# Two projections at other places in the turn of a pair of heads

### What is the reference?

```python
qkv = layernorm(x) @ W_attn.T + b_attn
q, k, v = split_heads(qkv)                       # 4 x 16 x 512 x 64
att = where(causal, q @ k.T / sqrt(64), -inf)
S = relu(att[:, 0]) without column 0 and the diagonal
FF = cumsum(shift_down(S))                       # over the rows
att = att - FF                                   # for all heads
keep = the 102 - 1 smallest FF of a row (fewer at the top) and the diagonal
y = softmax(where(keep, att, -inf)) @ v
x = x + y @ W_proj.T + b_proj
x = x + cross_attention(layernorm(x), ctx)       # 4 heads, 32 keys
x = x + moe_ffn(layernorm(x))                    # 8 experts, the best one
```

### What does the change do?

The projection of the queries stands between the first score step and the transposes of head B, and that of the keys between the values and the third score step. The waits that guard bank 7 are moved accordingly, and ScalarE's program takes the two copies, and the last exponentials of a turn, in the new order.

```diff
-            exps(0, *FIRST_ORDER[0:6])
+            exps(0, *FIRST_ORDER)
...
             for p in range(PAIRS_ALL):
                 b, n = divmod(2 * p, H)
-                exps(p, (1, 0), (1, 1))
-                for m in range(4):
-                    probT_evac(p, m)
+                probT_evac(p, 0)
+                probT_evac(p, 1)
+                if part_of(2 * p) < PARTS:
+                    qk_part(part_of(2 * p))
+                probT_evac(p, 2)
+                probT_evac(p, 3)
                 inv_evac(p)
                 probT_evac(p, 4)
                 if p + 1 < PAIRS_ALL:
-                    exps(p + 1, ORDER[0])
-                if part_of(2 * p) < PARTS:
-                    qk_part(part_of(2 * p))
-                if p + 1 < PAIRS_ALL:
-                    exps(p + 1, *ORDER[1:4])
+                    exps(p + 1, *ORDER[0:4])
...
                 if part_of(2 * p + 1) < PARTS:
                     qk_part(part_of(2 * p + 1))
                 if p + 1 < PAIRS_ALL:
-                    exps(p + 1, *ORDER[4:6])
+                    exps(p + 1, *ORDER[4:8])
...
             def spread_inverse(p):
                 pe.wait_ge(cols_ready, p + 1)
-                if p:
-                    pe.wait_ge(v_read, min(p + NT, GROUPS))
+                if part_of(2 * p) < PARTS:
+                    pe.wait_ge(qk_read, part_of(2 * p) + 1)
+                else:
+                    pe.wait_ge(v_read, GROUPS)
...
                 transpose_probs(p, 0)
                 if ahead:
                     scores(p + 1, 0)
+                if part_of(2 * p) < PARTS:
+                    if p:
+                        pe.wait_ge(v_read, min(p + NT, GROUPS))
+                    project(part_of(2 * p))
                 transpose_probs(p, 1)
                 if ahead:
                     scores(p + 1, 1)
                 spread_inverse(p)
                 transpose_rest(p)
                 if n == 0 and b:
                     attention_rows(b - 1)
-                if part_of(2 * p) < PARTS:
-                    pe.wait_ge(ib_read, p + 1)
-                    project(part_of(2 * p))
                 if 2 * p >= LAST and n in SIDE_TURNS:
                     pe.wait_ge(tr_read, 5 * p + 4)
                     side_step(n)
                 values(p)
+                if part_of(2 * p + 1) < PARTS:
+                    pe.wait_ge(ib_read, p + 1)
+                    project(part_of(2 * p + 1))
                 if ahead:
                     scores(p + 1, 2)
-                if part_of(2 * p + 1) < PARTS:
-                    pe.wait_ge(qk_read, part_of(2 * p) + 1)
-                    project(part_of(2 * p + 1))
```

### What does the profiler show before the change?

How to read it: one execution, slowest core, us unless ns; L and a number is a source line. 1 busy time by engine, 2 the same in 40 slices (tenths; PEclk the granted TensorE clock), 3 DMA queues, 4 the chain that set the end, 5 groups by cost and what they waited for, 6 DMA issues and landing times. The chain is left out here.

```text
span 654.5 us, 11111 instructions
## 1 busy us (share of the span) xinstructions
PE 579.3 (89%) x3348; PEld 376.1 (57%) x3348; DVE 481.3 (74%) x1695; ACT 360.8 (55%) x921; POOL 220.0 (34%) x308
## 2 busy tenths in 40 slices
PE   2998389999989999889999989888869999999994
PEld 0655255556555555555555555555545777777774
DVE  4899989897589988678999645656673847657552
ACT  2455557877767777767777877565652131130201
POOL 3266436453323343323333335322432210201100
PEclk9999689999989999999999999889898999999998
DMA  8100000000000000000000000000000000000000
GB/s 310 49 2 1 2 0 2 2 1 2 2 1 1 2 2 1 1 2 2 0 2 1 2 1 1 2 1 1 2 1 0 2 1 1 17 0 16 1 16 17
DMA packets 4424, 7.55 MB, mean 12 GB/s; under 512 B 601, under 2 KB 3193, under 8 KB 4114
## 3 DMA queue, kind: packets, MB, share of 16 engines
q1 hardware_dynamic: 4370, 6.90, 3.1%
HBM read 5.85 MB, written 1.05 MB: 11 GB/s over the span
## 5 line engine op out<-in xcount | busy, mean ns | idle before, releaser
L625 ACT ACTIVATE prob<-neg,low 128x384 f32<-128x384 f32 (+3 forms) x256 | 141.5, 558 | 9.4 <-DVE low L1271 9.4
L851 PE MATMUL bank<-ident,prob 128*128 128x128 f32 x640 | 93.8, 288 | 20.0 <-DVE low L1271 9.5
L402 POOL CAST qkh<-qk 128x512 fp32r<-128x512 f32 x64 | 39.7, 621 | 184.0 <-ACT qk L585 184.0
L630 ACT COPY probT<-bank 128x512 f32<-128x512 f32 x160 | 87.6, 587 | 23.0 <-PE bank L851 23.0
L851 PEld LDWEIGHTS bank<-ident,prob 128*128 128x128 f32 x640 | 74.2, 147 | 45.2 <-issue 19.4
L1233 DVE MATCH_REPLACE8 work<-best,work 128x131 f32<-128x131 f32 (+1 forms) x208 | 97.6, 480 | 0.0
L1225 DVE MAX8 best<-work 128x8 f32<-128x131 f32 (+1 forms) x208 | 89.0, 484 | 0.7
L384 POOL TENSOR_TENSOR qkl<-qk,qkh 128x512 fp32r<-128x512 f32 x64 | 82.4, 1288 | 12.1 <-POOLq L354 11.8
L828 PE MATMUL bank<-probT,VP 128*64 128x128 f32 (+3 forms) x512 | 77.7, 446 | 0.0
L816 PE MATMUL bank<-qkh 64*128 64x512 f32 (+3 forms) x256 | 51.8, 401 | 21.0 <-DVE low L1271 13.1
L1271 DVE CUSTOM_DVE_ANT_0 neg<-bank,room 128x512 f32<-128x512 f32 (+3 forms) x128 | 56.0, 485 | 9.4 <-PE bank L816 9.3
(11 more groups left out here) (200 smaller groups left out, 1133.0 us busy)
## 6 DMA issues: line engine op xcount, KB each, us to landing
w<-in_w SPq DMA_DIRECT2D x1, 2048.0 KB
x<-in_x SPq DMA_DIRECT2D x4, 256.0 KB, 6.1
w_in<-in_w_in SPq DMA_DIRECT2D x1, 1024.0 KB, 5.7
out<-bias SPq DMA_DIRECT2D x4, 256.0 KB, 2.3
w_proj<-in_w_proj SPq DMA_DIRECT2D x1, 512.0 KB
w_in<-in_w_v SPq DMA_DIRECT2D x1, 512.0 KB
w<-in_w SPq DMA_DIRECT2D x1, 256.0 KB
xwq<-in_xwq SPq DMA_DIRECT2D x1, 64.0 KB
```

The source lines that it names most:

```text
L402: own(nc.gpsimd.tensor_copy(qkh[i][:, part, :], qk[:, part, :]))
L625: activation(tile(prob[h], t), tile(neg[h], t), ACT.Exp, scale=-1.0, bias=low[h][:, t:t + 1], accum_out=total[:, t, h:h + 1]).then_inc(exp ...
L630: copy(probT[:, m, :], bank[4 if m % 2 else 3][:, :]).then_inc(tr_read, 1)
L851: ins = nc.tensor.transpose(to[:, first + (t - k) * P:first + (t - k + 1) * P], prob[h][:, QOFF[t] + k * P:QOFF[t] + (k + 1) * P], ident[: ...
```

### How long did it take before?

| | |
|---|---|
| time, median of 3 | 655.45 us (653.18 to 656.43) |
| profiled execution, its own time | 656.34 us |
| span of its profile | 654.5 us |
| granted TensorE clock, mean | 0.966 |
| TensorE busy | 579.3 us, 89% |
| VectorE busy | 481.3 us, 74% |
| ScalarE busy | 360.8 us, 55% |
| GpSimd busy | 220.0 us, 34% |
| of the stretch 260 to 360 us: TensorE, VectorE, ScalarE | 92.53, 83.97, 74.07 us |

### Did it help?

Faster: a run takes 3.1% less time than it did.

| | before | after |
|---|---|---|
| time, median of 4 | 654.63 us | 634.88 us (632.07 to 637.61) |
| ratio, 95% interval | | 0.969 (0.966 to 0.972) |
| profiled execution, its own time | 656.34 us | 637.61 us |
| span of its profile | 654.5 us | 634.8 us |
| loop, first to last output projection | 406.6 us | 386.0 us |

A forecast was written before the change was run, and what follows sets the result against it. The prediction took TensorE as the loop's bound: 14.4 us of vanishing waits plus half of 10.9 us made about 20 us, less 5 us given back, a net 14 to 15 us, so 641 us, range 632 to 651 us.

The forecast's parts named there:

- TensorE is the bound and only its waits can change.: Loop over pairs: TensorE, busy 92.53 of 100 us, is the bound; no instruction changes, only what it waits for.
- Three small waits vanish, 14.4 us: Loop, 110 to 460 us: TensorE's waits for GpSimd's split and ScalarE's copies of inverses and transposed probabilities nearly vanish, 14.4 us.
- The queries' projection in front takes half of the 10.9 us of waits for the minima.: Second score step: 1 us of projection in front takes half off TensorE's 10.9 us of waits for VectorE's minima.
- The third step's chain comes about 0.8 us closer to the next transposes and gives 5 us back.: Third score step to head A's transposes: 0.8 of 2.56 us goes; exponentials sometimes don't fit, mainly with pruning, costing 5 us.

### Why the time fell, and where the forecast was right and wrong

The cause is the move of the queries' projection. With it alone the kernel took 631.5 us, ratio 0.965 (0.962 to 0.968); with both moves it took 634.9 us, 0.969 (0.966 to 0.972); with the keys' move alone it took 667.4 us, 1.018 (1.015 to 1.020). ScalarE's new order of exponentials, put alone into the kernel before, left 654.6 us.

The queries' move saves in two ways, and a run tells them apart. Before, the queries' projection followed the spread inverses through the same PSUM bank, and TensorE stood still until ScalarE had copied these out. With the projection moved but that wait put back ahead of the values, the kernel took 640.7 us, ratio 0.979 (0.974 to 0.983). By the medians the wait is worth 9.2 us, by the ratios 1.3%, about 5 to 12 us, of the 23.6 us that the queries' move saves; in the traces it lengthens a turn by 0.3 us, about 8 us in 26 turns.

The rest, about 14 us, goes with the projection's new place: about 1 us of work that needs nothing now runs while ScalarE copies head A's transposed probabilities and VectorE makes the minima. With the queries' move alone, TensorE's waits for those copies went from 3.4 us to nothing and those for the minima from 13.1 to 7.7 us. That is 3.4 + 5.4 = 8.8 us of the 14, if each microsecond of wait was one of time; that is not shown, and with ScalarE's new order alone the first of the two fell to 0.8 us at nearly the same time. A part shows in no row of waits: an ordinary turn, with no wait but those for the inverses and the split, took 11.97 us before and 11.77 us with the projection moved and the wait kept. Why is open, and no run splits the remainder further.

The clock can be only a small part. The mean granted clock of the profiled runs was 0.966 before and 0.977 with the queries' move alone. But the kernel before, in the four runs beside it that also had a mean granted clock of 0.975, took 654.8 to 656.1 us, and the queries' move alone in a run at 0.975 took 634.3 us.

In an ordinary turn an earlier spread of the inverses does as much: with nothing else changed such a turn took 11.46 us, against 11.47 us with the queries' move. But the spread, put ahead of the second score step, then waited 18.8 us in all in the turns where VectorE is late, and the kernel took 649.0 us. The queries' projection needs nothing from VectorE, and so it showed no such wait in that place.

Point by point:

- *TensorE is the bound and only its waits can change.* That held in the main where the change pays, though 0.2 us of an ordinary turn went without a row of waits. And TensorE is not all that bounds the loop: with the keys moved, VectorE bounds the turns with pruning (below).
- *Three small waits vanish, 14.4 us: 5.4 for the split, 5.6 for the inverses, 3.4 for the copied probabilities.* They did vanish: for the split of the keys 5.8 us, for the inverses 6.1 us, for the copied probabilities 3.4 us over the whole loop. But the term was built from rows of waits. The wait for the inverses shows as 0.24 us in a turn; from the start of the last transposes to the start of the next matmuls it costs 0.31 us (0.84 against 0.53 us) with the values behind it, about 8 us in 26 turns; with the spread moved earlier it is 0.43 us (0.84 against 0.41 us) with the queries' projection behind it, as in the kernel before. And the run with the wait put back says 9.2 us (about 5 to 12) where the sum had 5.6 us. From the wait for the split no net gain is shown: the move that took it away made the kernel slower when done alone, and on top of the queries' move it took the time from 631.5 to 634.3 us, with intervals that overlap.
- *The queries' projection in front takes half of the 10.9 us of waits for the minima.* This step failed. Those waits went only from 13.1 to 12.0 us over the loop. The queries' projection does take 5.4 us off them when moved alone. But the forecast counted what came into the stretch from the third score step to the next second step, and what left it, the keys' projection, only as far as head A's transposes. With the keys' move alone these waits rose to 21.7 us; with both moves one projection has come and one has gone.
- *The third step's chain comes about 0.8 us closer to the next transposes and gives 5 us back.* It came 0.97 us closer (1.87 for 2.84 us), but the give-back was put at the wrong place. The exponentials did fit: no row shows head A's transposes waiting for them. What the keys' move costs is at the second step, one hand-off further on.

That hand-off can be read in a turn with pruning of the changed kernel. VectorE's rows, and TensorE's second step behind them (timeline):

```profile
203.46 0.29 DVE L1273 CUSTOM_DVE_ANT_0 neg<-bank,room 128x128 f32<-128x128 f32 x1 [0.40 <-PE bank L815]
...
206.44 1.68 DVE L1227 MAX8 best<-work 128x8 f32<-128x131 f32 x4
208.03 0.18 DVE L1280 RECIPROCAL inv<-total 128x8 f32<-128x8 f32 x1
208.13 0.64 DVE L1273 CUSTOM_DVE_ANT_0 neg<-bank,room 128x512 f32<-128x512 f32 x1
208.70 0.08 DVE L1273 DVE_READ_ACCUMULATOR2_ANT low<- 128x1 f32 x1
```

```profile
208.84 0.44 PE L815 MATMUL bank<-qkh 64*128 64x384 f32 x2
```

The first bias of a third step starts at 203.46 us, the four biases, a round of the search, the inverses and the first bias of the next pair follow without a gap, and the first minimum is out at 208.78 us: 5.3 us that VectorE needs, and TensorE's second step starts 0.06 us later. Here the two engines are level, and this turn, 11.32 us, has next to no room left on either. From the start of the last matmuls of the third step to the second step TensorE took 6.03 us before and 6.75 us with the queries' move alone, each time without a wait for VectorE. With both moves it takes 5.70 us, VectorE's 5.3 us and a hand-off on either side, and with the keys' move alone the same 5.70 us include 0.81 us of waits.

At the turn of a sequence VectorE fills the next search and has more to do. There the kernel before and the changed one show (second score step, timeline):

```profile
188.82 0.44 PE L816 MATMUL bank<-qkh 64*128 64x384 f32 x2 [2.31 <-DVE low L1271]
```

```profile
184.25 0.69 PE L815 MATMUL bank<-qkh 64*128 64x384 f32 x2 [3.59 <-DVE low L1273]
```

The changed kernel comes to this point with less waiting behind it and so waits longer here: of all that the small waits gave, these turns return a part. The two turns of this kind took 16.73 and 17.91 us, against 16.35 us each before and 14.19 and 15.67 us with the queries' move alone. Of the 2.5 us between 16.73 and 14.19, 1.5 us lie behind the wait: from the second step to the values it took 3.7 us at a mean granted clock of 0.55 with both moves, and 2.2 us at 1.00 with the queries' move alone. On the other side, with both moves most turns with pruning are 11.32 us long, against 11.35 to 11.91 us with the queries' move alone. Over the first 24 turns of the loop the two cancel: 285.6 us with both moves, 286.5 us with the queries' move alone. The other seven, where steps of the next block are mixed in, took 100.4 and 96.2 us in these two traces, and 98.4 us with both moves and the old order of exponentials; how much of that is the keys' move is open.

The forecast of 641 us thus had the direction and the first mechanism, and was 6 us short. By moves, it gave the queries' move 5.6 + 3.4 + 5.45, about 14.5 us, where that move alone saved 23.6 us; and it gave the keys' move 5.4 us less 5 us, about 0.4 us, where that move on top of the queries' saved nothing and may have cost about 3 us. So part of the closeness is luck: the queries' terms were too small, and the keys' move, if it cost anything, made up some of that.

### What carries over to other kernels?

Before work is moved on an engine, write down the stretches between its hand-offs to other engines, and for each what enters and what leaves: two moves that each look free can cancel, and one that removes a wait can open a larger one at the next hand-off. Size a wait by the time from the start of the work ahead of it to the start of the work behind it, with and without the wait; here the row of waits showed 0.24 us of 0.31 us. When a change is made of two moves, time each alone: here one gave the whole gain.

### What did the runs show of the hardware?

In the changed kernel, at the turn of a sequence, TensorE stood 3.59 us waiting for VectorE's minima, and the matmuls behind that wait ran at half the clock. The stretch views of the changed kernel, for the wait, the 2.95 us behind it and the values that follow (start:end, length, busy us of each engine, granted clock, DMA share, GB/s):

```profile
179.60:184.20 4.60, 1.06 (x9) 0.79 (x7) 4.60 (x17) 1.65 (x3) 0.51 (x1) 0.99 0.00 0
184.25:187.20 2.95, 2.95 (x14) 2.51 (x15) 2.95 (x13) 0.54 (x1) 1.90 (x3) 0.50 0.01 3
187.90:190.00 2.10, 2.10 (x18) 0.99 (x16) 1.95 (x5) 2.10 (x7) 0.00 (x0) 1.00 0.00 0
```

A granted clock of 0.50 is the lower of TensorE's two levels, 1.2 of 2.4 GHz; at it the second step's 384-column matmuls took 0.69 us a pair, where they take 0.44 us in other turns. So this wait cost more than itself. Not every wait did: with the queries' move alone TensorE waited 2.0 us at the same point, and the 2.2 us behind it ran at a granted clock of 1.00. The Trainium skill says in "TensorE: Matmul & The Clock Gate", Part 1, that the gate has a throttled and a full state and that recent activity sets which; the 0.50 and 1.00 here agree.
